# Recurrent layer of an audio tower on eight cores: the rows of a chunk edge kept in a ring by batch and multiplied by one masked table

**Profile.** How to read it: one execution, slowest core, us unless ns; L and a number is a source line. 1 busy time by engine, 2 the same in 40 slices (tenths; PEclk the granted TensorE clock), 3 DMA queues, 4 the chain that set the end, 5 groups by cost and what they waited for, 6 DMA issues and landing times. The chain is left out here.

```text
span 1806.4 us, 98069 instructions; the slowest of 8 cores (1786.7 to 1806.4 us)
## 1 busy us (share of the span) xinstructions
PE 1530.2 (85%) x43269; PEld 984.0 (54%) x43269; DVE 666.0 (37%) x2411; ACT 488.2 (27%) x2122; POOL 488.0 (27%) x955
## 2 busy tenths in 40 slices
PE   5888546288989899998988898989899999998898
PEld 2555314155566566665655555656566565665632
DVE  7445567323333233332332323323233233332243
ACT  3234324122222222222222222222222222222154
POOL 0000211452423333424324142332332424320010
PEclk9789655599999999999999999999999999999789
DMA  1000001300000000000000000000000000000100
GB/s 32 1 1 2 5 2 52 55 10 9 9 10 8 10 8 10 9 10 8 10 8 10 8 10 9 9 10 8 10 8 10 9 10 8 9 8 8 25 1 12
DMA packets 50940, 20.34 MB, mean 11 GB/s; under 512 B 36742, under 2 KB 49110, under 8 KB 50518
## 3 DMA queue, kind: packets, MB, share of 16 engines
q1 hardware_dynamic: 49062, 13.51, 3.9%
q10 hardware_dynamic: 1456, 0.56, 0.2%
HBM read 7.98 MB, written 1.48 MB: 5 GB/s over the span
## 5 line engine op out<-in xcount | busy, mean ns | idle before, releaser
L1978 PE MATMUL rec_bank<-rec_state,rec_h_diag 128*4 128x128 f32 x7968 | 300.2, 273 | 50.3 <-ACT rec_h_diag L1779 45.3
L2025 PE MATMUL rec_bank<-rec_state_turned,rec_y_diag 128*4 128x128 f32 x7936 | 282.8, 272 | 15.4 <-DVE rec_y_diag L1880 10.7
L1946 PE MATMUL rec_bank<-rec_c_own,rec_d_row 128*32 128x32 f32 (+8 forms) x4984 | 227.5, 266 | 23.1 <-DVE rec_d_row L1892 18.7
L1650 POOL COPY rec_h_cols<-rec_h_diag 128x16 f32<-128x16 f32 x248 | 52.4, 211 | 651.3 <-PE rec_bank L1988 651.3
L1978 PEld LDWEIGHTS rec_bank<-rec_state,rec_h_diag 128*4 128x4 f32 x7968 | 169.7, 86 | 92.1 <-ACT rec_h_diag L1779 70.5
L2025 PEld LDWEIGHTS rec_bank<-rec_state_turned,rec_y_diag 128*4 128x4 f32 x7936 | 168.2, 85 | 89.7 <-DVE rec_y_diag L1880 81.3
L1768 ACT ACTIVATE rec_h_row<-rec_bank 16x128 f32<-16x128 f32 x248 | 66.3, 267 | 430.1 <-PE rec_bank L1995 377.8
L1604 POOL TENSOR_TENSOR rec_c_own<-rec_c_raw,rec_sel_row 128x512 f32<-128x512 f32 (+3 forms) x240 | 174.1, 733 | 0.0
L1946 PEld LDWEIGHTS rec_bank<-rec_c_own,rec_d_row 128*32 128x32 f32 x4984 | 108.8, 110 | 80.1 <-DVE rec_d_row L1892 37.2
L1768 ACT ACTIVATE rec_y_row<-rec_bank 8x64 f32<-8x64 f32 x248 | 52.9, 213 | 364.7 <-PE rec_bank L2042 364.7
L1863 DVE SCALAR_TENSOR_TENSOR rec_om<-rec_h_diag,rec_tg 128x16 f32<-128x16 f32 x248 | 44.7, 180 | 229.8 <-ACT rec_tg L1781 229.8
(11 more groups left out here) (385 smaller groups left out, 2566.8 us busy)
## 6 DMA issues: line engine op xcount, KB each, us to landing
rec_d_rows<-rec_d_row SPq DMA_DIRECT2D x992, 2.0 KB
rec_y_rows<-rec_y_row SPq DMA_DIRECT2D x248, 2.0 KB
rec_h_rows<-rec_h_row SPq DMA_DIRECT2D x248, 8.0 KB
tab_gates_all<-between_gates_by_batch SPq DMA_DIRECT2D x8, 248.0 KB
tok_xin<-in_x_dram SPq DMA_DIRECT2D x2, 512.0 KB, 5.0
rec_ab_col<-between_ab SPq DMA_DIRECT2D x2, 512.0 KB
moe_wr<-in_L_ffn_W_dram SPq DMA_DIRECT2D x2, 512.0 KB
rec_c_raw<-between_c_windows SPq DMA_DIRECT2D x60, 8.0 KB
```

The costliest lines, as they stand in the source:

```text
L1650: e.tensor_copy(ap(Hcol, k, [B * CH, 2], [CH, B]), by_key).then_inc(h_kept, 1)
L1946: mm = e.matmul(bank[q][grp(j), 32 * (k + lo):32 * (k + hi)], drow[:, t % 2, 32 * j:32 * j + 32], Cm[q][:, SLOTS[k] + lo:SLOTS[k] + hi, :] ...
L1978: mm = e.matmul(psP[low(g, 4), :], hdiag[:, own:own + 4], SM[now][:, hf, 2 * g + u, :], start=(hf == 0 and u == 0), stop=(hf == 1 and u == 1))
L2025: e.matmul(psB[low(2 * hf + v, 4), :], ydiag[:, v, 4 * u:4 * u + 4], SMT[now][:, 2 * u + v, hf, :], start=(u == 0), stop=False)
```

**Timings so far.**

| | before |
|---|---|
| measured, median of 3 | 1807.28 us (1803.23 to 1812.93) |
| profiled execution, its own time | 1808.18 us |
| its span (slowest core) | 1806.4 us (the cores: 1786.7 to 1806.4) |
| PE busy | 1530.2 us, 85% |
| PE weight load | 984.0 us, 54% |
| DVE / ACT / POOL busy | 37% / 27% / 27% |
| mean granted TensorE clock, core 7 | 0.932 |
| block_terms L1938 | 2944 matmul records |
| add_gradient L1946 | 4984 matmul records, 227.5 us |

**Task.**

```python
def step(carry, xs):
    cp, cm = carry
    k_t, v_t, q_t, a_t, th_t, e_t = xs
    g = jax.vmap(jax.grad(loss_fn))(cp, k_t, v_t)        # mean((mlp(k) - v)**2)
    nm = tree_map(lambda m, gg: m * s(e_t) - s(th_t) * gg, cm, g)
    np_ = tree_map(lambda p, m: p * (1.0 - s(a_t)) + m, cp, nm)
    out_t = jax.vmap(_mlp, in_axes=(0, 0))(np_, q_t)
    return (lax.stop_gradient((np_, nm))), out_t
_, ys = jax.lax.scan(step, (cur_p, cur_m), xs)           # 248 steps
```

**Patch.** The d row of each step is written to a ring of two tables (128 partitions: 8 batches x 16 slots of the chunk) instead of the table by time. At the chunk's last step the ring is multiplied by a table `edge_own` in which each partition holds the coefficients of its own batch and zeros for the others, so that one matmul serves all batches: 8 matmuls for the first column step, and 8 more in each of the next chunk's first three steps for the columns 1 to 2, 3 to 8 and 9 to 15. In steps 1 to 4 of the next chunk, DMAs copy the ring's rows into the old table by time; in steps 7 to 14 these older rows are multiplied batch by batch, one half of the time axis, from chunk 8 on both. The initial matrix's products (first_weights) move from steps 7, 12, 13, 14 to 3, 4, 5, 6. The coefficients of the edge are stored to a DRAM table by two DMAs a part, and loaded back once a chunk; GpSimd spreads them over the batches.

```diff
...
+def store_edges(nc, e, CW, CE, c, part, stored):
+
+    R, row, slot, k = part
+    t = slice(CH * c + CH, CH * c + 2 * CH)
+    for s in range(2):
+        e.dma_start(CE[c, :, slot:slot + k, s, :].rearrange("b k t -> k b t"), CW[row:row + k, R, :, s, t]).then_inc(stored, 16)
+
+
+def copy_parts(c):
+
+    return [(b, *part) for part in product_parts(c) for b in range(B)]
+
+
 def store_weights(nc, e, Wth, UE, WD, c, part, stored):
...
     (R, row, slot, k), table = part
...
                 for s in range(2):
                     e.dma_start(CD[NCH - 1, :, s, used_slots:, :].rearrange("b k t -> b (k t)"), zero[:, 0:(CH - used_slots) * CH]).then_inc(stored, 16)
-                n += 3
+                e.dma_start(CE[0, :, 0:1, :, :].rearrange("b k s t -> b (k s t)"), zero[:, 0:2 * CH]).then_inc(stored, 16)
+                n += 4
                 for c in (0, NB - 1):
                     for lo, hi in idle_slots(c):
                         e.dma_start(WD[c, :, lo:hi, :].rearrange("b k t -> b (k t)"), zero[:, 0:(hi - lo) * (BW + 1)]).then_inc(stored, 16)
...
                 for part in product_parts(1):
                     store_products(nc, e, CW, CD, 1, part, ahead)
+                for c in range(2):
+                    for part in product_parts(c):
+                        store_edges(nc, e, CW, CE, c, part, ahead)
                 e.wait_ge(weighed, 2 * len(pairs))
                 for part in weight_parts(1):
                     store_weights(nc, e, Wth, UE, WD, 1, part, ahead)
...
     AHEAD = 7
...
-    FIRST = (AHEAD, 12, 13, 14)
+    FIRST = (3, 4, 5, 6)
+    EDGES = ((0, 1), (1, 3), (3, 9), (9, CH))
+    COPY = 1
     SLOTS = [sum(CH - k for k in range(j)) for j in range(CH + 1)]
     with ExitStack() as ctx:
         S = Space(nc, ctx, "rec")
...
         Hrow, Yrow = sb("h_rows", [128, HID]), sb("y_rows", [128, D])
         Drow = sb("d_rows", [TL, 2, B, HID])
+        Dring = [sb(f"d_ring{q}", [128, HID]) for q in range(2)]
+        edge, edge_own = sb("edge", [128, 2, CH]), sb("edge_own", [128, CH, B, 2])
...
         crow0 = sb("c_raw_first", [128, 2, CH, CH])
         crow, ww = sb("c_raw", [128, 2, CH, CH]), sb("w_raw", [128, BW + 1])
...
         scored_back, weighed_back, y_turned, y_out = sem("scored_back"), sem("back_weighed"), sem("y_turned"), sem("y_row_copied")
         back, d_ready = sem("back"), sem("d_ready")
+        edge_set, kept_in = sem("edge_own_set"), sem("d_rows_kept")
...
         h_in, y_in, d_in = ([sem(f"{n}_landed{q}") for q in range(2)] for n in "hyd")
...
         c_ready, w_ready, scaled, wy_ready = sem("c_slots"), sem("w_tables"), sem("state_scaled"), sem("wy_ready")
         gathered, new_terms, new_state, turn, new_turned = sem("gathered"), sem("new_terms"), sem("new_state"), sem("state_turned"), [sem(f"state_turned_copied{q}") for q in range(2)]
-        H_DMA, Y_DMA, D_DMA, RAW_DMA, V_DMA = 16, 16, 4 * 16, 4 * 16, 16
+        H_DMA, Y_DMA, D_DMA, RAW_DMA, V_DMA = 16, 16, 4 * 16, 5 * 16, 16
         weights = sem("weights")
...
         def landed(e, sems, unit, n):
...
                 if (n + 1 - q) // 2:
                     e.wait_ge(sems[q], unit * ((n + 1 - q) // 2))
+
+        def copied(c):
+
+            return 16 * sum(len(copy_parts(a)) for a in range(min(c, NCH - 2)))
...
         def place(t):
...
                     e.tensor_tensor(w_end[:, c % 2, :, :], ap(ww, BW - LAG, [0, 2], [LAG, 2]),
                                     even_odd[:, :].unsqueeze(2).to_broadcast([128, 2, 2]), ALU.mult).then_inc(w_ready, 1)
+
+                def edge_weights(c):
+
+                    e.wait_ge(raw_in, RAW_DMA * (c + 1))
+                    e.wait_ge(gathered, c + 1)
+                    e.tensor_tensor(edge_own[:, :, :, :], ap(edge, 0, [1, CH], [0, B], [CH, 2]),
+                                    own_batch[:, :].unsqueeze(1).unsqueeze(3).to_broadcast([128, CH, B, 2]), ALU.mult).then_inc(edge_set, 1)
...
                 def scale(c, part):
...
                 e.wait_ge(inputs, 16 * 7)
                 w_tables(0)
-                e.wait_ge(raw_first, RAW_DMA)
+                e.wait_ge(raw_first, 4 * 16)
                 for k in range(3):
                     c_slot(0, k)
...
                         if 2 <= i < CH - 2:
                             c_slot(c + 1, i - 2)
+                        if i == CH - 3:
+                            edge_weights(c)
                         if i == CH - 2:
                             for slot in range(CH - 4, CH):
                                 c_slot(c + 1, slot)
...
                                 bass.AP(first.tensor, first.offset + (j % 2) * 2 * CH * CH, [[2 * 2 * CH * CH, 4], [1, 2 * CH * CH]])).then_inc(sem_, 16)
...
+            def load_edge(e, c):
+                e.dma_start(edge[:, :, :].rearrange("p s t -> p (s t)"), CE[c].rearrange("b k s t -> (b k) (s t)")).then_inc(raw_in, 16)
+
             def load_w(e, c):
                 e.dma_start(ww[:, :], WD[c].rearrange("b k t -> (b k) t")).then_inc(w_in, 16)
...
                         e.wait_ge(y_ready, t)
                         load_v(e, c + 1)
+                        e.wait_ge(edge_set, c)
+                        load_edge(e, c)
                     if r == 0 and m + 1 < NB and t:
                         e.wait_ge(w_ready, 2 * (m + 1))
                         e.wait_ge(stored, 16 * n_stored)
...
                         store_products(nc, e, CW, CD, c + 2, product_parts(c + 2)[i - 1], stored)
                         n_stored += 1
+                    if c + 3 < NCH and 7 <= i < 7 + len(product_parts(c + 2)):
+                        store_edges(nc, e, CW, CE, c + 2, product_parts(c + 2)[i - 7], stored)
+                        n_stored += 2
                     if m + 2 < NB and 1 <= r < 1 + len(weight_parts(m + 2)):
                         store_weights(nc, e, Wth, UE, WD, m + 2, weight_parts(m + 2)[r - 1], stored)
                         n_stored += 1
...
                     e.wait_ge(d_ready, t + 1)
                     if i == CH - 1:
-
-                        e.wait_ge(gathered, c + 2)
+                        e.wait_ge(gathered, c + 1)
+                        if c:
+                            e.wait_ge(kept_in, copied(c))
                     for j in QUAD:
-                        e.dma_start(Drow[t % TL:t % TL + 1, t // TL, j % 2:B:2, HALF * (j // 2):HALF * (j // 2) + HALF], drow[32 * j:32 * j + 4, t % 2, :]).then_inc(d_in[t % 2], 16)
+                        e.dma_start(bass.AP(Dring[q], (CH * (j % 2) + k) * HID + HALF * (j // 2), [[2 * CH * HID, 4], [1, HALF]]), drow[32 * j:32 * j + 4, t % 2, :]).then_inc(d_in[t % 2], 16)
+                    if 0 < c < NCH - 1 and COPY <= i < AHEAD - 1:
+                        if i == COPY:
+                            landed(e, d_in, D_DMA, CH * c + CH - 1 - CH)
+                        parts = copy_parts(c - 1)
+                        n = -(-len(parts) // (AHEAD - 1 - COPY))
+                        for b, R, row, slot, rows in parts[n * (i - COPY):n * (i - COPY) + n]:
+                            e.dma_start(Drow[row:row + rows, R, b, :], Dring[(c - 1) % 2][CH * b + slot:CH * b + slot + rows, :]).then_inc(kept_in, 16)
                     if t == 0:
-                        e.wait_ge(ahead, 16 * (len(product_parts(1)) + len(weight_parts(1))))
+                        e.wait_ge(ahead, 16 * (3 * len(product_parts(1)) + 2 * len(product_parts(0)) + len(weight_parts(1))))
                         load_raw(e, 1)
                         load_v(e, 1)
+                        load_edge(e, 0)
                         e.wait_ge(w_ready, 2)
                         load_w(e, 1)
                 landed(e, h_in, H_DMA, L)
...
                 then(e.tensor_tensor(w0s[:, :], w0s[:, :], p0s[:, :], ALU.add))
                 e.nop().then_inc(set_v, 1)
-                for t in (hdiag, hsp, ydiag, Hcol, Ycol, ycur, Hrow, Yrow):
+                for t in (hdiag, hsp, ydiag, Hcol, Ycol, ycur, Hrow, Yrow, *Dring):
                     zeroed(t)
                 for ps in (psP, psB, psSp):
                     e.memset(ps, 0.0)
...
                             mm = e.matmul(outputs(c)[grp(g), :, hf, 2 * b:2 * b + 2], Drow[:, R, b, HALF * hf + 32 * g:HALF * hf + 32 * g + 32],
                                           CW[:, R, b, :, CH * c:CH * c + CH].rearrange("p s t -> p t s"), start=False, stop=True, skip_group_check=True)
+                    return mm
+
+                def edge_terms(c, lo, hi):
+
+                    for hf in range(2):
+                        for g in QUAD:
+                            mm = e.matmul(outputs(c + 1)[grp(g), lo:hi, hf, :], Dring[c % 2][:, HALF * hf + 32 * g:HALF * hf + 32 * g + 32],
+                                          edge_own[:, lo:hi, :, :].rearrange("p t b s -> p t (b s)"), start=False, stop=True, skip_group_check=True)
                     return mm
...
                 def add_gradient(t, lo, hi):
...
                     if last > LATER:
```

(30 more changed lines are left out.)

**After the run.** New time over old: 1.0185, so slower.

The changed kernel took 1839.75 us, median of 4 (1833.71 to 1848.37), beside 1805.95 us for the kernel before in the same comparison. The ratio is 1.0185, 95% interval [1.0134, 1.0236]: some 33 us slower.

What follows compares the result with a forecast made beforehand. The prediction took TensorE (PE) to bound the recurrent layer, with the DMA-issuing queue close behind. PE work minus 4, stalls minus 16 and late y rows plus 6 took 1807 us to 1793 us, range 1773 to 1813.

Steps and rivals of the forecast that it cites:

- late y rows: Steps with added copies, edge load and stores: the overfilled queue delays y rows, 0.4 us a chunk, plus 6 us.
- PE's work: Recurrent layer: cheaper edge products, older rows mostly in PE's idle time, input products leaving three steps; minus 4 us.
- PE's stalls: In bursts or the two steps behind: about 24 us of waits for nothing shown; two thirds go, minus 16 us.
- its stated parts: At the chunk edges: 0.1 us saved an edge and 1.4 us more at the one needing both row blocks.
- instructions arriving too slowly: At the edge bursts: the forecast's reading of PE's "issue" waits, about 24 of about 30 us in the layer.
- The queue's free 0.9 us a step: DMA-issuing queue, each step: some 0.9 us free; two copies at about 0.5 us each just overfill it in four steps.
- The strongest way to the other side: Recurrent layer: stalls follow instruction count and only move, late y rows cost 1.5 us a chunk; about 1820 us.

**Why the prediction was wrong.**

**The main cause of the slowdown is late y rows: the change's additional DMAs stand in the queue that also issues the y row of every step.** A y row is the short row that each step sends by DMA into a table that the next step's products read; when it is late, PE (TensorE) stands. PE's waits for y rows grew from 15.1 to 43.1 us, of 31.7 us by which the scan grew on core 7. Without the ring's copies and without the edge's loads and stores, but with all its products, the kernel took 1816.5 us (ratio to the kernel before 1.0041 [1.0013, 1.0069]) in place of 1839.75 us (1.0185 [1.0134, 1.0236]). The kernel before with nothing but these DMAs added took 1862.9 us (1.0297 [1.0239, 1.0354]), and its waits for y rows grew by 50 us.

Two terms of the forecast failed. It had PE's work at minus 4 us, PE's stalls at minus 16 and late y rows at plus 6; on core 7 these came out as minus 5.6, plus 9.3 and plus 28. (A chunk is 16 steps of the scan; its edge is the last step, where the kernel before does its burst of older products. An "issue" wait is one in which PE waits for nothing that the profile's lists name.)

- *PE's work would fall by 4 us, the masked product having as many columns as the products by batch.* About right as a sum, though its stated parts come to some 3 us: all that is neither a y wait nor an "issue" wait fell by 5.6 us. PE's busy time in the scan did not fall, it rose from 1186 to 1210 us; the older rows' products went into idle time, and the waits for the activation and the d row shrank by 19 us on that account.
- *Two thirds of the 24 us of stalls around the bursts would go once the burst was spread.* Wrong. They did go from the edge: the "issue" waits of the steps 15 and 0 fell from 24.0 to 6.6 us. But in the other steps they rose from 5.6 to 32.3 us, and in all from 29.6 to 38.9. In chunks 1 to 7, with one group of older products a step (8 matmuls, one batch), the sum fell by 2 us in the mean of the eight cores, from 12.3 to 10.3. In chunks 8 to 14, where the change does two groups a step (one for each half of the time axis), it rose from 16.6 to 29.5. With the second group left out these chunks had 11.3 us in that mean and the kernel took 1812.3 us (1.0017); with the same products put in one burst at the edge they had 23.5 us and it took 1838.6 us (1.0163). The mistake was to treat "spread out" as "gone" without counting what a step then holds.
- The forecast read these stalls as instructions arriving too slowly, and that part holds. A queue brings PE's instructions in packets of 16384 bytes, one for every 253 that are recorded in the scan, and 347 of the 365 "issue" waits of the kernel before (all cores) end 1.2 to 1.6 us after such a packet has ended, where only 290 of the 2540 other waits do. The Trainium skill, "Runtime: NRT & Kernel Launch", section "Instruction fetch mechanics", says that instructions are refilled in blocks of 16 KiB, 256 instructions, and that the fetch is hidden behind the issue of instructions. The trace agrees on the block (343 packets and 5.62 MB before). It does not agree that the fetch is hidden: 29.6 us of such waits before, 24.0 of them around bursts of 256 PE instructions (128 matmuls and their weight loads) in 1.41 us. Why a given block is late stays open.
- *Late y rows would cost 0.4 us a chunk, 6 us in all.* The right mechanism, but far too small: 28 us. Three things were missed. The queue's free 0.9 us a step was set against two copies of 0.5 us; on core 7 they took 0.57 us at the median and up to 1.94, so a y row in steps 2 to 5 was issued 0.45 to 0.56 us late on average, in each of four steps, and the y waits behind the copies grew from 3.2 to 22 us. Chunk 8 has 16 copies, since its rows cross the two halves of the table: four a step took up to 3.18 us, and the y waits of this chunk alone grew from 0.5 to 11.8 us. And in step 0 the queue issues six loads (five before); before, the burst and the stall behind it on PE gave it the time for them. With the burst gone, the y row's issue in step 0 came 1.17 us late in place of 0.24, and the wait in the next step grew from 0.9 to 7.1 us; without any of the added DMAs it was still 4.9 us. With the second half's products put back as a burst, the same six loads left the y row's issue on time (0.03 to 0.10 us late in chunks 9 to 14). So some 4 of the 28 us belong to the burst that is gone and not to added DMAs.
- *The strongest way to the other side: the stalls only move while late y rows cost 1.5 us a chunk, 1820 us.* This is nearest to what happened, but with a larger price for the y rows (2 us a chunk) and stalls that grew. It had been given too small a chance (0.13 for slower by over 0.5%), and its own figure, about 1825 us when its terms are added up, still lay 15 us short.
- That it is the issue and not the transfer that is late: with the same copies in the same steps issued by ScalarE, the y row was issued on time (0.03 us) and 3.0 of the 22 us of y waits in steps 3 to 6 were left. The kernel took 1856.9 us all the same, since the gate activation then stood behind the issues. GpSimd's queue was not tried.
- About 7 us remain in the kernel without the additional DMAs. In the mean of the eight cores its scan is 5.1 us longer than before: its "issue" waits are 9.0 us longer, its y waits 2.3, and the rest is 6.2 us shorter. So what remains is mostly the wait for instructions. Fewer, larger copies, or the copies of chunk 8 spread over more steps, were not tried.

**What to carry to other kernels.**

Before work is moved in a step-by-step scan, add up for each kind of step what its DMA-issuing queue does and when the most urgent transfer comes next. Charge each added DMA at its issue time from the trace, in the steps where it falls, and count by themselves the steps in which the table's pieces are split. A burst on the busiest engine also gives time to everything else: list what the others do behind it before it is taken away. Stalls that a burst causes are not removed by spreading it unless what each step then holds is less than what the step can take: here the chunks whose steps hold 334 recorded PE instructions had little less of them than with bursts (10.3 us in place of 12.3), those with 366 nearly twice as much (29.5 in place of 16.6).

**What the runs showed of the hardware that was not expected.**

- PE can wait for its own instructions: in the kernel before 29.6 us of a scan of 1312 us, nearly all one or several blocks of 253 recorded instructions apart. The waits end 1.2 to 1.6 us after the block's packet has ended (347 of 365).
- The time that a DMA takes to issue depends on where it writes. The d row's DMA, four pieces of 512 B from four partitions, took 587 ns at the median with its pieces in one partition of the table by time, and 506 ns with them in four partitions of the ring: 2.48 against 2.17 us for the four of a step. The copies' median, 16 pieces of 1 KB, was 573 ns. The tile views of core 7, before and after:

```profile
L1738 SPq DMA_DIRECT2D rec_d_rows<-rec_d_row x992: 572/587/842, 366.3 to 1674.3; - x199
```

```profile
L1782 SPq DMA_DIRECT2D rec_d_ring<-rec_d_row x992: 504/506/899, 368.7 to 1708.2; - x199
...
L1789 SPq DMA_DIRECT2D rec_d_rows<-rec_d_ring x120: 544/573/1936, 461.3 to 1609.8; - x120
```

- The queue is held for 0.5 to 0.65 us by each of the six small DMAs of a step (h row 0.62, y row 0.61, four of the d row 0.59 each in the kernel before); the products that need a y row begin 1.76 us at the least after the start of its issue. The Trainium skill, "DMA: Bandwidth & Descriptors", section "Anatomy of one DMA — SWDGE (gpsimd) path", gives about 50 ns for the sequencer's dispatch and about 2.0 us for the fixed cost in all, for DMAs that GpSimd issues. Those here are issued by SyncE; their time to the products is near the second figure, but their hold on the queue is over ten times the first, and it is this hold that added copies run into.
- A DMA that ScalarE issues holds its next instruction back: two took 1.14 us, and the activation behind them began 1.25 us after the first issue, though the product that it needs had been done 0.39 us before.
